# A graph network layer on one core: POOL makes a third of the slot weights that DVE made alone

## The chip, the cores and the metric

The kernel runs on one core of one Trainium2 chip. The core has five engines that run side by side and wait for each other through semaphores: PE (TensorE, matrix products into PSUM banks), DVE (VectorE), ACT (ScalarE), POOL (GpSimd) and SP (which here only issues DMAs). The metric is device time in microseconds for one execution of the whole program. Before the change the median of three runs is 542.88 us (542.65 to 543.41).

## The reference

Four residual layers over a feature matrix x (2048 x 128) and a 0/1 adjacency matrix adj (2048 x 2048, about two edges in each row). Each layer is normalised, clamped at zero and added back. The change touches layer 0, a graph attention layer with four heads:

```
h = maximum(layernorm(x), 0)
wh = (h @ weight).reshape(n, 4, 32)
e[i, j, head] = leaky_relu(logit_parent[i, head] + logit_child[j, head], 0.2)
att = softmax over j of (e where adj[i, j] > 0, else -9e15)
h_prime[i] = sum over j of att[i, j, head] * wh[j, head]
x = x + h_prime
h = maximum(layernorm(x), 0)        # input of layer 1
```

Layer 1 is a mean over neighbours, layer 2 a polynomial of adj with three terms, layer 3 a second attention. They follow layer 0 in the program and are not touched.

## The kernel before

The 2048 nodes are 16 row tiles (T) of 128. A row tile has few edges, so layer 0 first collects them. For each row tile `it`, the columns that have an edge at all are given slots: three chunks of slots (NC = 3) of 128, 128 and 64 used places. The work of one row tile ("turn `it`" below) has these steps:

- DVE, `one_hot(it)`: two comparisons build the selection matrix G (lines 1770 and 1773).
- PE, `gather(it)`: 64 products with G collect, slot by slot, the features and weights (L1203) and the edge rows (L1205) into PSUM.
- ACT, `slot_copies(it)`: two copies to SBUF, `wc` (L824) and `ATc` (L826).
- DVE, `slot_weights(it)`: for each of three chunks and four heads, one instruction that takes the larger of a row of `rows` and a scalar of `wc`, and multiplies it by `ATc` (L1787). These 12 instructions fill `zc`, the slot weights.
- PE, `slot_output(it)`: 24 matmul records (12 products) with `zc` and `wc` (L1222), then a copy by ACT to `Oc` (L833).

PE runs the row gather(0), gather(1), gather(2), output(0), gather(3), output(1) and so on: a gather is two tiles ahead of the output. DVE runs one_hot(it+1), slot_weights(it). The order on each engine is the order of the code. In every fourth turn DVE has more to do: after turn 5, 9 and 13 `finish` divides four finished tiles (L1686 to L1693), after turn 6, 10 and 14 `added` adds them to X and takes the moments for the next normalisation (L1698, L1522, L1525, L1527), and after turn 7, 11 and 15 `shift` (L1703) uses `rstd`, which POOL computes from the variance (L562, four in a row in `rstd_of(1)`, which stands after the loop over the tiles; each waits for its variance). POOL has nothing else to do in the loop.

After turn 15 ACT runs `relu` for twelve tiles (L816), then copies output 14, then PE makes output 15; with its copy begins the tail of layer 0 on DVE (L1686 and on), whose result layer 1 needs.

Of the kernel before, what the change touches and what calls it, by code (L numbers as in the profile page):

```python
# [87 lines left out]
def gnn_stack(nc, x, adj, w0, att0, w2, w3, a3, out):  # L88
    ctx = ExitStack()
    with ctx:  # L90
# [142 lines left out]
        def const(name, shape, dt=F32):  # L233
            size = 1
            for n in shape[1:]:
# [137 lines left out]
        pc_ready = sem("pc_ready")  # L373
        pc_used = sem("pc_used")
# [50 lines left out]
                  some_ready: 2, gathered: 2, w_copied: 2, e_copied: 2, pc_ready: 4,  # L425
# [69 lines left out]
        def _(sp):  # L495
# [19 lines left out]
            def by_slots():  # L515
                for it in range(T):
                    if it >= 2:
                        sp.wait_ge(pc_ready, it + 3)
                    sp.dma_start(rows[it % 2][:, :], tau[H * it:H * it + H, :].rearrange("h p -> (h p)").partition_broadcast(P)
                                 ).then_inc(rows_loaded[it % 2], 16)  # L520
                    store_rows(it)
# [21 lines left out]
        def _(pool):  # L543
# [68 lines left out]

            def over_all():
# [17 lines left out]
                pool.wait_ge(bc_bank, 48)  # L631

            def by_slots():
                for b in range(4):
                    nc.gpsimd.memset(zc[b][0:HP, NC - 1, :, :], 0.0).then_inc(zc_zero, 1)
                pool.sem_inc(diag_ready, 48)
                pool.wait_ge(zc_zero, 4)

            choose(pool, 0, by_slots, over_all)

            def rstd_group(layer, q):
                ts = slice(GT * q, GT * q + GT)
                pool.wait_ge(var_ready, NG * layer + q + 1)
                nc.gpsimd.tensor_tensor(rstd[:, ts], var[:, ts], power[:, ts], ALU.pow).then_inc(rstd_ready, 1)
# [6 lines left out]
            rstd_of(1)  # L651
# [86 lines left out]
        def _(act):  # L738
# [81 lines left out]
            def slot_copies(it, b):  # L820

                act.wait_ge(gathered, it + 3)
                act.wait_ge(pc_used, it + 1)
                nc.scalar.copy(wc[b][:, :, :].rearrange("p c w -> p (c w)"), bank[b % 2][:, 0:NC * WC]).then_inc(w_copied, 1)  # L824
                act.wait_ge(pc_ready, it + 3)
                nc.scalar.copy(ATc[b % 2][:, :, :].rearrange("p c i -> p (c i)"),  # L826
                               bank[2 + b % 2][:, 0:NC * P]).then_inc(e_copied, 1)
# [237 lines left out]
        def _(pe):  # L1065
# [148 lines left out]
            def slot_output(it, b):  # L1214

                pe.wait_ge(pc_ready, it + 5)
                pe.wait_ge(w_copied, it + 3)
# [271 lines left out]
        def _(dve):  # L1489
# [288 lines left out]
            def slot_weights(it, b):  # L1778
# [5 lines left out]
                for c in range(NC):  # L1784
# [7 lines left out]
            def by_slots():  # L1792
# [12 lines left out]
                dve.wait_ge(pc_ready, T + 4)  # L1805
                first_splits()
# [372 lines left out]
```

## Time and profile before

| | |
|---|---|
| median of 3 runs | 542.88 us (542.65 to 543.41) |
| the profiled execution | 544.14 us, span 542.3 us, so 1.8 us outside the span |
| the loop over slot tiles | from about 84 us to 207 us of the span |
| PE, DVE, ACT, POOL busy over the span | 78%, 77%, 47%, 21% |
| mean granted clock of TensorE | 0.879 |

The span is what the trace covers, from the first to the last instruction. Times below are microseconds from its start. A row of the timeline names the start, how long the row lasts, the engine, the line of the code, the operation, what it writes and reads with shapes, and how many instructions are merged in the row. In square brackets stands the time for which the engine was idle before it, and the engine and line that ended that.

### The profile page before, as it was taken

The page shows a single profiled execution, that of the slowest core. Times are in us where ns is not written, and L with a number is a line of the kernel's source. Part 1 is how long each engine was busy: PE and PEld are TensorE (multiplying, and loading weights), DVE is VectorE, ACT ScalarE, POOL GpSimd, SP SyncE. Part 2 cuts the span into 40 slices and gives each one's busy share as a digit, 9 for nine tenths or more (in the row PEclk, how much of TensorE's full clock was granted, in tenths as well). Part 3 has the DMA queues.
Part 4 walks back from the last instruction along what each step waited for, and adds up shares of the span by engine and source line. Part 5 has one row for each costly group of instructions (what it writes and reads, how often), then busy time and mean ns, then how long its engine had stood idle before and what let it go on. Part 6 is the DMA issues. An engine that isn't in the chain of part 4 may idle for free.

```text
span 542.3 us, 10314 instructions
## 1 busy us (share of the span) xinstructions
PE 420.6 (78%) x4073; PEld 384.0 (71%) x4073; DVE 416.4 (77%) x881; ACT 252.2 (47%) x343; POOL 111.8 (21%) x110
## 2 busy tenths in 40 slices
PE   0796617799898989979979989862609776889996
PEld 0696617799898986535569988842609766778996
DVE  2869987889999996976889558647999979996122
ACT  1899700111111141213546565443878757565563
POOL 2106800000101000010216435214640000001251
PEclk9996556799899987979989989985858887999999
DMA  7999003333333300000000300006551000000011
GB/s 274 387 343 341 21 7 118 117 117 118 118 116 102 131 0 1 1 1 1 1 2 1 133 1 1 0 2 197 171 177 42 1 0 1 0 1 1 1 40 39
DMA packets 13028, 42.42 MB, mean 78 GB/s; under 512 B 1263, under 2 KB 4271, under 8 KB 10799
## 3 DMA queue, kind: packets, MB, share of 16 engines
q1 hardware_dynamic: 9839, 33.28, 17.1%
q0 software_dynamic: 2160, 7.87, 4.8%
q10 hardware_dynamic: 976, 0.59, 0.4%
q8 instruction: 31, 0.51, 0.4%
q14 instruction: 22, 0.18, 0.1%
HBM read 32.24 MB, written 9.48 MB: 77 GB/s over the span
## 4 chain that ended last, share of the span: by engine, by line
PE 48%; DVE 38%; ACT 5%; issue 4%; POOL 2%; DMA 2%; DVEq 0%; ACTq 0%; POOLq 0%; SPq 0%
PE bank L1282 13%; PE bank L1203 9%; DVE near L1657 6%; PE bank L1467 5%; PE bank L1222 5%; PE bank L1457 4%; DVE Fl L2119 4%; DVE Fl L2109 3%; DVE Fl L2112 3%; PE bank L1205 3%; PE bank L1238 2%; DVE stats L1522 2%; DMA X<-in_x 2%; DVE Fl L2105 2%; DVE zc L1787 1%
## 5 line engine op out<-in xcount | busy, mean ns | idle before, releaser
L1282 PE MATMUL bank<-pcs,Ar 128*128 128x256 f32 x752 | 95.4, 289 | 7.4 <-DVEq L1554 4.1
L1282 PEld LDWEIGHTS bank<-pcs,Ar 128*128 128x128 f32 x752 | 92.9, 196 | 9.2 <-DVEq L1554 4.5
L1203 PE MATMUL bank<-whp,G 128*128 128x136 bf16 x768 | 68.6, 236 | 11.8 <-DVE G L1773 11.8
L649 POOL CAST Ar<-AT 128x2048 fp32r<-128x2048 bf16 x24 | 46.4, 1945 | 151.6 <-PE bank L1467 93.7
L1457 PE MATMUL bank<-ident,Fl 128*128 128x128 f32 x240 | 41.1, 302 | 46.5 <-DVE Fl L2119 35.5
L1203 PEld LDWEIGHTS bank<-whp,G 128*128 128x128 bf16 x768 | 60.0, 106 | 12.5 <-issue 7.9
L1467 PE MATMUL bank<-XW,aT 128*128 128x128 f32 x480 | 67.6, 289 | 0.0
L1457 PEld LDWEIGHTS bank<-ident,Fl 128*128 128x128 f32 x240 | 31.7, 157 | 48.7 <-DVE Fl L2119 37.3
L1467 PEld LDWEIGHTS bank<-XW,aT 128*128 128x128 f32 x480 | 63.1, 206 | 0.0
L1787 DVE SCALAR_TENSOR_TENSOR zc<-rows,wc,ATc 128x128 f32<-128x128 f32 (+1 forms) x192 | 53.6, 349 | 9.1 <-ACT wc L824 5.6
L1205 PE MATMUL bank<-AT,G 128*128 (+1 forms) x256 | 59.1, 231 | 0.0
L1013 ACT ACTIVATE aT<-bank 128x512 f32<-128x512 f32 x60 | 35.0, 595 | 34.7 <-PE bank L1457 34.7
L1222 PE MATMUL bank<-wc,zc 128*128 128x33 f32 x384 | 47.6, 284 | 2.3 <-ACT Oc L833 2.3
L1222 PEld LDWEIGHTS bank<-wc,zc 128*128 128x128 f32 x384 | 46.6, 201 | 2.5 <-issue 2.5
L824 ACT COPY wc<-bank 128x408 f32<-128x408 f32 x16 | 8.0, 499 | 83.6 <-PE bank L1205 83.6
L1238 PE MATMUL bank<-pcs,A 128*128 128x385 bf16 x256 | 46.6, 345 | 0.0
L877 ACT CAST Ar<-AT 128x2048 fp32r<-128x2048 bf16 x24 | 45.5, 1905 | 0.0
L1082 PE MATMUL bank<-identb,A 128*128 128x128 bf16 x256 | 24.1, 268 | 24.9 <-ACT A L750 17.2
L1238 PEld LDWEIGHTS bank<-pcs,A 128*128 128x128 bf16 x256 | 26.3, 103 | 19.6 <-issue 4.2
L1082 PEld LDWEIGHTS bank<-identb,A 128*128 128x128 bf16 x256 | 20.9, 122 | 26.1 <-issue 19.6
L562 POOL TENSOR_TENSOR rstd<-var,power 128x4 f32<-128x4 f32 x8 | 11.4, 1429 | 131.4 <-DVE var L1527 131.4
L889 ACT COPY accs<-bank 128x256 f32<-128x256 f32 x48 | 17.8, 374 | 41.6 <-PE bank L1282 41.5
(259 smaller groups left out, 722.0 us busy)
## 6 DMA issues: line engine op xcount, KB each, us to landing
a<-in_adj SPq DMA_DIRECT2D x16, 1024.0 KB, 5.9
at_rows<-AT SPq DMA_DIRECT2D x16, 512.0 KB, 4.5
rows<-tau SPq DMA_DIRECT2D x16, 256.0 KB, 3.5
OH<-lo_rows SPq DMA_DIRECT2D x1, 1728.0 KB, 6.5
out<-X SPq DMA_DIRECT2D x4, 256.0 KB, 2.2
AT<-at_rows,idx POOLq DMA_INDIRECT x15, 5.1
W<-in_L_gnn_W ACTq DMA_DIRECT2D x1, 192.0 KB, 6.2
attB<-in_L_gnn_att_weight ACTq DMA_DIRECT2D x1, 128.0 KB, 5.2
```

Of the source, the lines that this page charges most:

```text
L649: nc.gpsimd.tensor_copy(Ar[t % 4][:, :, :], AT[:, :, t * P:t * P + P]).then_inc(ar_even, 1)
L877: nc.scalar.copy(Ar[t % 4][:, :, :], AT[:, :, t * P:t * P + P]).then_inc(ar_odd, 1)
L1013: nc.scalar.activation(aT[n % 2][:, BANK * c:BANK * c + BANK], bank[c][:, :], ACT.Exp).then_inc(aT_ready, 1)
L1082: last = nc.tensor.transpose(bankb[2 * (it % 2) + grp][:, P * k:P * k + P], A[:, it, P * jt:P * jt + P], identb[:, :])
L1203: nc.tensor.matmul(bank[b % 2][:, WC * c:WC * c + WC], G[b % 2][:, jt, :], whp[:, jt, k, :], start=jt == first and k == 0, stop=jt == end ...
L1205: last = nc.tensor.matmul(bank[2 + b % 2][:, P * c:P * c + P], G[b % 2][:, jt, :], AT[:, jt, bass.ds(it * P, P)], start=jt == first, stop= ...
L1222: last = nc.tensor.matmul(bank[7][:, F1 * h:F1 * h + F1], zc[b][:, c, h, :], wc[b][:, c, F1 * h:F1 * h + F1], start=c == 0, stop=c == NC - 1)
L1238: last = nc.tensor.matmul(bank[b][:, 0:PC], A[:, kt, t * P:t * P + P], pcs[:, kt, 0:PC], start=kt == 0, stop=kt == T - 1)
L1282: last = nc.tensor.matmul(bank[WIDE[number][t % 3]][:, 0:2 * D], Ar[t % 4][:, kt, :], pieces[:, kt, :], start=kt == 0, stop=kt == tiles - 1)
L1457: last = nc.tensor.transpose(bank[c][:, P * k:P * k + P], Fl[n % 3][:, BANK * c + P * k:BANK * c + P * k + P], ident[:, :])
L1467: last = nc.tensor.matmul(bank[4 + n % 2][:, 0:D], aT[n % 2][:, BANK * c + P * k:BANK * c + P * k + P], XW[:, 4 * c + k, 0:D], start=c == ...
L1787: last = nc.vector.scalar_tensor_tensor(zc[b][ps, c, h, :], rows[b % 2][ps, P * h:P * h + P], wc[b][ps, c, H * F1 + h:H * F1 + h + 1], ATc ...
```

## The change

DVE's `slot_weights` leaves out chunk 0: eight instructions a turn instead of twelve. POOL makes chunk 0 in five: four `tensor_scalar` (128x128, the larger of `rows` and a scalar of `wc`), and, after a wait for the last of these, one `tensor_tensor` over all four heads (128x512) that multiplies by `ATc`. POOL waits for what DVE waits for: both copies by ACT, the load of `rows`, and the output of four turns before. A new semaphore `share_ready` says that POOL's part is done. PE waits for it before output(it), ACT before it writes an `ATc` again, SP before it loads `rows` again, DVE once before `first_splits`. Three of POOL's four `rstd` steps of layer 1 move into the loop, behind its part of turns 7, 11 and 15.

```diff
+                for it in range(T):
+                    b, c = it % 4, 0
+                    pool.wait_ge(w_copied, it + 3)
+                    pool.wait_ge(e_copied, it + 3)
+                    pool.wait_ge(rows_loaded[it % 2], 16 * (it // 2) + 16)
+                    pool.wait_ge(pc_used, it + 1)
+                    for h in range(H):
+                        last = nc.gpsimd.tensor_scalar(
+                            zc[b][:, c, h, :], rows[b % 2][:, P * h:P * h + P],
+                            wc[b][:, c, H * F1 + h:H * F1 + h + 1], None, ALU.max)
+                    last.then_inc(larger_ready, 1)
+                    pool.wait_ge(larger_ready, it + 1)
+                    last = nc.gpsimd.tensor_tensor(
+                        zc[b][:, c, :, :], zc[b][:, c, :, :],
+                        ATc[b % 2][:, c, :].unsqueeze(1).to_broadcast([P, H, P]), ALU.mult)
+                    last.then_inc(share_ready, 1)
+                    pool.wait_ge(share_ready, it + 5)
+                    if it >= 7 and it % GT == 3:
+                        rstd_group(1, (it - 7) // GT)
...
-            rstd_of(1)
+            rstd_group(1, NG - 1)
...
@@ slot_copies, ACT
                 act.wait_ge(pc_ready, it + 3)
+                act.wait_ge(share_ready, it + 3)
...
@@ slot_output, PE
                 pe.wait_ge(pc_ready, it + 5)
+                pe.wait_ge(share_ready, it + 5)
...
@@ slot_weights, DVE
-                for c in range(NC):
+                for c in range(1, NC):
```

POOL's own row before, at the loop: the four memsets of `zc`, then the end of the branch, then the four `rstd` steps of layer 1.

```order
L635 MEMSET zc_93 64x512
L635 MEMSET zc_94 64x512
L635 MEMSET zc_95 64x512
L635 MEMSET zc_96 64x512
L442 UNCONDITIONAL_BRANCH
L562 TENSOR_TENSOR rstd<-var,power 128x4 x4
```

The same place now, from turn 6 to turn 8:

```order
L655 TENSOR_SCALAR zc_95<-rows_103,wc_99 128x128 x4
L660 TENSOR_TENSOR zc_95<-zc_95,ATc_101 128x512
L655 TENSOR_SCALAR zc_96<-rows_104,wc_100 128x128 x4
L660 TENSOR_TENSOR zc_96<-zc_96,ATc_102 128x512
L619 TENSOR_TENSOR rstd<-var,power 128x4
L655 TENSOR_SCALAR zc_93<-rows_103,wc_97 128x128 x4
L660 TENSOR_TENSOR zc_93<-zc_93,ATc_101 128x512
```

The `rstd` step of group 0, which stood behind nothing but its own wait, now stands behind POOL's part of turn 7.

DVE's row before, from turn 6 to turn 7:

```order
L1787 SCALAR_TENSOR_TENSOR zc_95<-rows_103,wc_99,ATc_101 128x128 x8
L1787 SCALAR_TENSOR_TENSOR zc_95<-rows_103,wc_99,ATc_101 64x128 x4
L1698 TENSOR_TENSOR X<-X,Oc 128x512
L1522 BN_STATS stats<-X 128x6 x4
L1525 BN_AGGR mv<-stats 128x2 x4
L1527 TENSOR_SCALAR var<-mv 128x4
L1770 TENSOR_TENSOR G_91<-iota,slotb 128x1664
L1773 TENSOR_TENSOR G_91<-iota,slotb 128x384
L1787 SCALAR_TENSOR_TENSOR zc_96<-rows_104,wc_100,ATc_102 128x128 x8
L1787 SCALAR_TENSOR_TENSOR zc_96<-rows_104,wc_100,ATc_102 64x128 x4
L1703 SCALAR_TENSOR_TENSOR var<-mv,rstd 128x4
```

And now:

```order
L1813 SCALAR_TENSOR_TENSOR zc_95<-rows_103,wc_99,ATc_101 128x128 x4
L1813 SCALAR_TENSOR_TENSOR zc_95<-rows_103,wc_99,ATc_101 64x128 x4
L1724 TENSOR_TENSOR X<-X,Oc 128x512
L1548 BN_STATS stats<-X 128x6 x4
L1551 BN_AGGR mv<-stats 128x2 x4
L1553 TENSOR_SCALAR var<-mv 128x4
L1796 TENSOR_TENSOR G_91<-iota,slotb 128x1664
L1799 TENSOR_TENSOR G_91<-iota,slotb 128x384
L1813 SCALAR_TENSOR_TENSOR zc_96<-rows_104,wc_100,ATc_102 128x128 x4
L1813 SCALAR_TENSOR_TENSOR zc_96<-rows_104,wc_100,ATc_102 64x128 x4
L1729 SCALAR_TENSOR_TENSOR var<-mv,rstd 128x4
```

Nothing on DVE changes place: four of the twelve weight instructions of each turn are gone.

## Rows read from the trace of the kernel before

**Rows 1.** Busy time in two stretches; columns as in the first row.
```profile
core 0: us, PE busy (x) PEld busy (x) DVE busy (x) ACT busy (x) POOL busy (x), PEclk, DMA share, GB/s
104.40:132.90 28.50, 28.34 (x379) 28.23 (x376) 25.13 (x64) 5.48 (x14) 0.00 (x0) 1.00 0.34 117
140.90:146.40 5.50, 5.50 (x66) 5.50 (x66) 5.44 (x15) 0.00 (x0) 0.15 (x1) 0.69 0.20 64
```

**Rows 2.** Who waited for whom, 91.6 to 198.4: total, times, longest.
```profile
PE bank L1203 <- DVE G L1773: 6.9, 6, 3.5
DVE zc L1787 <- ACT wc L824: 5.6, 6, 2.0
```

**Rows 3.** Timeline of PE: outputs, and gathers that it waited for.
```profile
97.95 0.52 PE L1203 MATMUL bank<-whp,G 128*128 128x136 bf16 x3 [3.54 <-DVE G L1773]
...
110.76 2.82 PE L1222 MATMUL bank<-wc,zc 128*128 128x33 f32 x24
...
117.15 2.82 PE L1222 MATMUL bank<-wc,zc 128*128 128x33 f32 x24
...
136.67 2.82 PE L1222 MATMUL bank<-wc,zc 128*128 128x33 f32 x24
140.90 0.34 PE L1203 MATMUL bank<-whp,G 128*128 128x136 bf16 x3 [1.41 <-DVE G L1773]
146.26 2.82 PE L1222 MATMUL bank<-wc,zc 128*128 128x33 f32 x24
```

**Rows 4.** Timeline of DVE, turn 4 and the start of turn 5.
```profile
118.39 3.37 DVE L1787 SCALAR_TENSOR_TENSOR zc<-rows,wc,ATc 128x128 f32<-128x128 f32 x12 [0.62 <-ACT wc L824]
121.79 1.89 DVE L1770 TENSOR_TENSOR G<-iota,slotb 128x1664 bf16<-128x1664 bf16 x1
...
124.70 3.36 DVE L1787 SCALAR_TENSOR_TENSOR zc<-rows,wc,ATc 128x128 f32<-128x128 f32 x12 [0.56 <-ACT wc L824]
```

**Rows 5.** Timeline of DVE and POOL where a G meets an rstd step.
```profile
138.30 1.89 DVE L1770 TENSOR_TENSOR G<-iota,slotb 128x1664 bf16<-128x1664 bf16 x1
138.48 2.58 POOL L562 TENSOR_TENSOR rstd<-var,power 128x4 f32<-128x4 f32 x1 [56.49 <-DVE var L1527]
140.10 0.55 DVE L1773 TENSOR_TENSOR G<-iota,slotb 128x384 bf16<-128x384 bf16 x1
140.58 1.13 DVE L1787 SCALAR_TENSOR_TENSOR zc<-rows,wc,ATc 128x128 f32<-128x128 f32 x4
...
195.00 2.55 DVE L1787 SCALAR_TENSOR_TENSOR zc<-rows,wc,ATc 128x128 f32<-128x128 f32 x9
195.07 1.15 POOL L562 TENSOR_TENSOR rstd<-var,power 128x4 f32<-128x4 f32 x1 [24.90 <-DVE var L1527]
```

**Rows 6.** Timeline of DVE and POOL in layer 2, additions beside casts.
```profile
321.26 1.91 POOL L649 CAST Ar<-AT 128x2048 fp32r<-128x2048 bf16 x1
322.68 1.03 DVE L1558 TENSOR_TENSOR sg<-accs 128x512 f32<-128x512 f32 x1 [4.90 <-ACT accs L889]
323.86 0.69 DVE L1966 TENSOR_TENSOR sg<-sg,ys 128x512 f32<-128x512 f32 x1
324.22 2.09 POOL L649 CAST Ar<-AT 128x2048 fp32r<-128x2048 bf16 x1 [1.05 <-PE bank L1282]
324.58 2.26 DVE L1967 TENSOR_TENSOR X<-X,sg 128x512 f32<-128x512 f32 x1
```

**Rows 7.** POOL's groups by form over the whole program.
```profile
L606 POOL CAST whp<-rest 128x544 bf16<-128x544 f32 x8 | 5.1, 640 | 0.5
L594 POOL TENSOR_TENSOR rest<-WX,vcol 128x528 f32<-128x528 f32 x4 | 4.3, 1077 | 0.2
L556 POOL CAST identb<-ident 128x128 bf16<-128x128 f32 x1 | 0.3, 285 | 0.1
```

**Rows 8.** Durations of the rstd steps: least, median, longest.
```profile
L562 POOL TENSOR_TENSOR rstd<-var,power x8: 1009/1042/2587, 11.7 to 211.7; 128x4 f32<-128x4 f32 x8
```

**Rows 9.** Timeline of ACT, relu for twelve tiles.
```profile
196.29 4.72 ACT L816 ACTIVATE h<-X,var,rstd 128x128 f32<-128x128 f32 x12
```

More of the change, by code:

```diff
@@ L373, in gnn_stack @@
         pc_ready = sem("pc_ready")
+        share_ready = sem("share_ready")
+        larger_ready = sem("larger_ready")
         pc_used = sem("pc_used")
@@ L424, in gnn_stack @@
         CREDIT = {uv_free: 2, p_free: 2, oT_ready: 4, o_turned: 2, o_kept: 2, at_copied[0]: 2, at_copied[1]: 2, mm_copied: 2,
-                  some_ready: 2, gathered: 2, w_copied: 2, e_copied: 2, pc_ready: 4,
+                  some_ready: 2, gathered: 2, w_copied: 2, e_copied: 2, pc_ready: 4, share_ready: 4,
                   acc_used: 2,
@@ L518, in by_slots @@
                         sp.wait_ge(pc_ready, it + 3)
+                        sp.wait_ge(share_ready, it + 3)
                     sp.dma_start(rows[it % 2][:, :], tau[H * it:H * it + H, :].rearrange("h p -> (h p)").partition_broadcast(P)
@@ L611, in _, with rstd_group @@
                     pool.wait_ge(pieces0_ready, count)
+            def rstd_group(layer, q):
+                ts = slice(GT * q, GT * q + GT)
+                pool.wait_ge(var_ready, NG * layer + q + 1)
+                nc.gpsimd.tensor_tensor(rstd[:, ts], var[:, ts], power[:, ts], ALU.pow).then_inc(rstd_ready, 1)
             def over_all():
@@ L631, in over_all @@
                 pool.wait_ge(bc_bank, 48)
+                for q in range(NG - 1):
+                    rstd_group(1, q)
             def by_slots():
@@ L637, in by_slots @@
                 pool.wait_ge(zc_zero, 4)
+                for it in range(T):
[17 more added lines that the diff above has]
+                        rstd_group(1, (it - 7) // GT)
             choose(pool, 0, by_slots, over_all)
[L641 to L644, printed above, removed]
             def even_tile(t, done):
@@ L1805, in by_slots @@
                 dve.wait_ge(pc_ready, T + 4)
+                dve.wait_ge(share_ready, T + 4)
                 first_splits()
```

## The prediction

> **What bounds the kernel now.** I read the busy times by stretch first [rows 1]. In the steady part of the slot loop (104.4 to 132.9) PE is busy for 28.34 of 28.50 us at a granted clock of 1.00, DVE for 25.13, POOL for nothing. So there PE bounds and DVE follows with a little room. Two outputs in a row start 6.39 us apart (110.76 and 117.15) [rows 3]. DVE's turn lasts as long (118.39 to 124.70), but 0.56 us of it is a wait for ACT's copy, so its work takes 5.75: twelve weights in 3.4 us, G in the rest [rows 4]. The list of waits says the same from both sides: DVE waits 5.6 us in six places for ACT, PE waits 6.9 us in six places for G [rows 2].
>
> PE's waits tell where DVE is the one that paces. The long one at the start, 3.54 us before 97.95, is for G of tile 2, which DVE makes behind the weights of tile 0. The next long one, 1.41 us before 140.90, is for G of tile 8 [rows 3]: there `finish` and `added` stand in DVE's row. The outputs around it start 9.59 us apart (136.67, 146.26), 3.2 more than a steady turn. Half of that is clock: over the 5.5 us from 140.9 the mean granted clock was 0.69 [rows 1], which is 3.4 us at 1.2 GHz in place of 2.4 (2 x 0.31 x 5.5) and 1.7 us of work lost, just after PE had been idle. The same pattern comes back every four turns.
>
> **What is removed.** Four of DVE's twelve weight instructions in a turn. Four of them in a row take 1.13 us, the last one 0.34, so they start 0.263 us apart [rows 5]; the four cost 4 x 0.263 = 1.05 us a turn, 16.8 us over 16 turns. If that were all, DVE would be below PE everywhere.
>
> **What is added, by itself.** POOL's five instructions. The product is close to a row we have: 128x528 in f32 with a broadcast operand took 1.077 us [rows 7], so 512 take about 1.05. A `tensor_scalar` with a scalar from SBUF is not in the trace. From below it is bounded by the cast of the same size, 0.285 us. From above I use the two-input product: the casts of 128 and 544 give 0.285 and 0.640, so 0.18 us is fixed and 0.00085 us goes to each element; the product has 1.077 - 0.18 = 0.90 for 528, or 0.22 for 128, which makes 0.40. I take 0.33: one tensor input like the cast, and one small read more. POOL's part is then 4 x 0.33 + 0.08 + 1.05 = 2.4 us after ACT's copy, with DVE's eight at 2.2. PE wants it only behind the next gather, so POOL's own length is hidden even at 0.40.
>
> **What is added, for DVE.** The two engines do not run freely beside each other. In layer 2 an addition of two SBUF tensors on DVE, 0.69 us when undisturbed (the one at 323.86), took 2.26 beside a cast on POOL. The cast ended at 326.31; the addition ended at 326.84, so its 0.69 us began at 326.15, 0.15 before the cast's end. The one at 322.68 took 1.03 and began in the same way 0.15 before the end of its cast [rows 6]. The other way round, the rstd step at 138.48, 1.01 us when undisturbed [rows 8], took 2.58: it waited for G, to about 140.05 [rows 5]. Both G and all of DVE's weight instructions read two SBUF tensors, and all five new POOL instructions read SBUF. So each keeps the other out, and the question is for how long.
>
> A POOL instruction keeps DVE out for its duration less 0.15 us: 0.90 for the product, 0.18 for a `tensor_scalar`. A small gap is open between two weight instructions of DVE: the rstd step at 195.07 came 0.07 after one had started, took 1.15, so it waited 0.14 and ran from 195.21, and the next weight at 195.26 was not delayed [rows 5]. That is 0.05 us that POOL can use without harm. The price to DVE is 4 x (0.18 - 0.05) + (0.90 - 0.05) = 1.37 us a turn, against 1.05 saved: 0.32 us more a turn, not less. With 0.285 for the `tensor_scalar` it is 1.19 (0.14 more); with 0.40 it is 1.65 (0.60 more).
>
> The Trainium skill, page "SBUF — State Buffer", section "Who interferes with whom", states this rule: a VectorE instruction with two SBUF inputs contends with a GpSimd instruction that reads SBUF, and whoever comes second is blocked until the first is done. Rows 5 and 6 agree in kind. It also says that the pair is held for the whole instruction; there the rstd step speaks against it: it lasted until 141.06, and the second G at 140.10 and the weights at 140.58 ran beside it one close behind the other. By the page's sentence DVE would lose each POOL instruction in full, which is the first rival below.
>
> **Which turns count.** In most turns the extra 0.32 goes into DVE's wait of 0.56. It reaches PE where G is awaited with no wait of DVE in between: behind the weights of turn 0 (G of tile 2), of turns 5 and 6, 9 and 10, and 13. Six turns x 0.32 = 1.9 us. Turns 14 and 15 are covered by ACT, which needs 4.72 us for twelve relus [rows 9]: eight of them run before `shift` of group 2 is needed. The moved rstd steps cost nothing where POOL is through with its part of the turn when DVE ends its weights; if POOL is behind, up to 1.0 us each. The four memsets, the branch and the last rstd step are the same. The added waits of PE, ACT and SP are for POOL's part of the same turn (PE) or two turns back (ACT and SP), done before they ask. Behind ACT's wait stands the copy of `ATc`, behind that both engines' next turn, so it would cost at once, but it has a turn and a half of room.
>
> **The sum.** 544.14 for the profiled execution + 1.9 = 546.0. That execution lies 1.3 above the median of the runs, so for the median 542.88 + 1.9 = 544.8 us. For this case alone, with a `tensor_scalar` between 0.285 and 0.40, the extra is 0.8 to 3.6 us; a half-clock stretch more or less is 1.7 us. That makes 542.0 to 548.2.
>
> **Rivals.**
>
> *Held for nearly the full duration, no use of the gaps or slow handing over* (slower). The price per turn is 4 x 0.28 + 1.0 - 1.05 = about 1.1 us. Then the 0.56 of room is used up in every turn: 6 x 1.1 + 10 x 0.5 = 11.6, less 1.6 that falls beside `added`, whose eight statistics instructions read one tensor: 10 us, 552.9. For it: in rows 6 the block is nearly the whole cast, and the zc instructions are many and short, so the port changes hands ten times a turn. Against it: no row shows a cost of handing over.
>
> *POOL behind in its row* (slower). If each `tensor_scalar` loses a round against DVE, or meets a G (1.74 us), POOL ends its part late, and three `shift` wait for rstd behind the product: 3 x 1.0 on top of 1.9, 547.8. For it: POOL has the rstd step now in the same row. Against it: in the turns with `shift` DVE itself is late.
>
> *The contention is real but smaller than the saving* (faster). POOL's four `tensor_scalar` of turns 7, 11 and 15 run beside the statistics, or take 0.25; DVE gains 0.2 us a turn, PE's wait before 140.90 shrinks and with it the half-clock stretch goes: 0.2 x 6 + 1.7 = 2.9 us, 540.
>
> *The two engines run side by side* (faster). DVE gains the full 1.05: PE's waits for G of about 6.9 us nearly vanish, a half-clock stretch of 1.7 with them, less 2.5 that stay at the start (of the 3.54 only 1.05 goes): 6.1 us, 536.8. It would need rows 5 and 6 not to hold for these instructions. I see no reason for it.
>
> **How the numbers follow.** 0.48 for the forecast, 0.18 for the full hold, 0.12 for POOL behind, 0.16 for the smaller contention, 0.06 for side by side. What a measurement here can tell is about 0.2%, 1.1 us, so "same" is 541.8 to 544.0. The forecast's own range lies 0.20 in "same", 0.28 above. The smaller contention gives 0.13 to faster and 0.03 to same. Faster 0.19, same 0.23, slower 0.58. For 8 in 10 I go from 540.3, leaving out below it mainly the last rival and part of the one before, to 551.5, leaving out part of the full hold.
>
> **What would show it.** In the profile after: the eight weights of a turn last not 2.2 us but 3 or more, with one of them near 1.1 us long (the product) and others above 0.34. A `tensor_scalar` on POOL lasts about 0.33 alone and more beside DVE; the product 1.05 alone, and up to 2.8 where it meets G. PE still waits for G before the gathers of tiles 2, 8 and 12, somewhat longer. The loop ends about 2 us later, at 208.5, and all after it is shifted alike. The forecast is wrong if DVE's eight take 2.2 us beside POOL, if steady turns grow beyond 6.39 us, or if PE's waits name POOL.

## The result: 1.4% slower, and the profile after

The changed kernel takes 550.44 us (median of 4 runs, 547.84 to 551.74) against 542.76 for the kernel before in the same rounds. The ratio is 1.0141, with a 95% interval of 1.0113 to 1.0170: 7.7 us slower, where 1.9 were forecast. The profiled execution of after took 547.84 us, the fastest of its four, and 3.7 more than the profiled one of before. So the trace shows about half of the difference, which has to be kept in mind below. Ratios leave out executions more than 1.5% above the fastest of their kernel: none here, one of ten in the run of the first and the fourth together, four of ten in that of the product alone.

Busy time over the whole program, kernel after (microseconds, share of the span, instructions):

```profile
PE 422.2 (77%) x4073; PEld 385.0 (71%) x4073; DVE 413.2 (76%) x817; ACT 252.3 (46%) x343; POOL 197.1 (36%) x190
```

DVE has 64 instructions fewer, which by the prediction's 0.263 us apiece are 16.8 us. Its busy time is only 3.2 us less than the 416.4 of before. A DVE instruction that is held up once it has started counts as busy, as the 1.397 in the rows below does, so most of the rest came back as standing still. POOL went from 111.8 to 197.1: 85.3 us in 16 turns, 5.3 a turn, where the prediction had 2.4.

POOL's and DVE's instructions of one line, kernel after (least, median and longest duration in ns, first and last start):

```profile
L655 POOL TENSOR_SCALAR zc<-rows,wc x64: 592/705/2706, 92.0 to 199.8; 128x128 f32<-128x128 f32 x64
L660 POOL TENSOR_TENSOR zc<-zc,ATc x16: 1261/1268/2880, 97.2 to 200.8; 128x512 f32<-128x512 f32 x16
L1813 DVE SCALAR_TENSOR_TENSOR zc<-rows,wc,ATc x128: 337/352/1397, 91.6 to 199.9; 128x128 f32<-128x128 f32 x64, 64x128 f32<-64x128 f32 x64
```

The maximum is never shorter than 0.592 us, above the upper bound of 0.40 that the prediction set. The longest of DVE's weights took 1.397, 1.05 more than the median; an experiment below with the product alone shows that it is the product that does this.

Stretches of the slot loop (columns as in rows 1). The first two rows are of after: a piece in which PE bounds, and the whole way from output 0 to output 13. The third is that same way in before.

```profile
104.00:128.00 24.00, 24.00 (x340) 24.00 (x340) 21.81 (x43) 4.03 (x11) 23.27 (x21) 1.00 0.38 130
101.94:196.54 94.60, 90.02 (x1148) 89.44 (x1145) 84.14 (x182) 14.94 (x39) 77.59 (x70) 0.93 0.32 110
```

```profile
104.37:193.27 88.90, 85.52 (x1148) 85.02 (x1145) 82.81 (x224) 14.94 (x39) 5.16 (x2) 0.98 0.32 109
```

Where PE bounds, nothing is lost: PE is still full at a clock of 1.00. But POOL now is full as well, 23.27 of 24.00 us. Over the whole way after takes 5.7 us more. PE stands still for 1.2 of them (4.58 us against 3.38), and for the other 4.5 it works, on the same 1148 matmuls, at a mean granted clock of 0.93 in place of 0.98. So most of what the trace loses here is not PE's waits but the slower clock that follows some of them: in after it was 0.50 (1.2 GHz) from 131.5 to 136.7 and from 147.6 to 151.0, each time just after a wait for G.

The timeline of DVE and POOL in a steady turn of after (start, duration, engine, line, operation; in brackets the idle time before and what ended it):

```profile
109.58 3.36 DVE L1813 SCALAR_TENSOR_TENSOR zc<-rows,wc,ATc 128x128 f32<-128x128 f32 x8 [0.73 <-ACT ATc L851]
109.90 1.43 POOL L660 TENSOR_TENSOR zc<-zc,ATc 128x512 f32<-128x512 f32 x1
111.42 4.87 POOL L655 TENSOR_SCALAR zc<-rows,wc 128x128 f32<-128x128 f32 x4
112.98 1.89 DVE L1796 TENSOR_TENSOR G<-iota,slotb 128x1664 bf16<-128x1664 bf16 x1
114.78 0.55 DVE L1799 TENSOR_TENSOR G<-iota,slotb 128x384 bf16<-128x384 bf16 x1
```

DVE's eight weights take 3.36 us, as long as its twelve did in [rows 4]. POOL's row is late: the product that runs beside these weights stands ahead of the turn's maxima in its row, so it belongs to the turn before, and the maxima that follow run beside G and take 4.87 us for four. POOL hardly ever waits here: its part of a turn, stretched by DVE, fills the turn of 6.39 us. The eight weights and the two G together take 5.75 us of DVE, as much as all of its work did before, so the 1.05 saved is just eaten by the product. In turn 5 it is worse, because the late product of turn 4 meets the weights and that of turn 5 meets `finish`, whose last instruction takes 1.66 in place of 0.69:

```profile
122.27 3.37 DVE L1813 SCALAR_TENSOR_TENSOR zc<-rows,wc,ATc 128x128 f32<-128x128 f32 x8 [0.56 <-ACT ATc L851]
127.24 1.27 POOL L660 TENSOR_TENSOR zc<-zc,ATc 128x512 f32<-128x512 f32 x1
127.39 1.66 DVE L1719 TENSOR_TENSOR Oc<-Oc,tcol 128x512 f32<-128x512 f32 x1
```

Who waited for whom in the slot loop of after (total, times, longest):

```profile
DVE var L1729 <- POOL rstd L619: 8.6, 3, 3.2
PE bank L1228 <- DVE G L1799: 7.0, 7, 2.5
```

The first row is new: in before DVE never waited for an rstd step in this loop. The second is the 6.9 us of [rows 2] almost unchanged, but in seven places instead of six, and the places differ: the first wait has shrunk from 3.54 to 2.47, and the rest have grown from 3.4 to 4.6. This is what such a wait does, in the turn where the first one falls (DVE and POOL, after):

```profile
139.34 2.38 DVE L1813 SCALAR_TENSOR_TENSOR zc<-rows,wc,ATc 128x128 f32<-128x128 f32 x8
139.44 2.94 POOL L655 TENSOR_SCALAR zc<-rows,wc 128x128 f32<-128x128 f32 x4 [4.94 <-ACT wc L848]
142.47 1.27 POOL L660 TENSOR_TENSOR zc<-zc,ATc 128x512 f32<-128x512 f32 x1
143.82 1.04 POOL L619 TENSOR_TENSOR rstd<-var,power 128x4 f32<-128x4 f32 x1
144.89 0.16 DVE L1729 SCALAR_TENSOR_TENSOR var<-mv,rstd 128x4 f32<-128x4 f32 x1 [3.17 <-POOL rstd L619]
145.01 1.89 DVE L1796 TENSOR_TENSOR G<-iota,slotb 128x1664 bf16<-128x1664 bf16 x1
```

DVE is through with its weights at 141.72 and does nothing until the rstd step ends behind POOL's maxima and product. The next G starts 3.17 us late. PE waits for it, as it did for the G behind turn 5:

```profile
127.48 2.82 PE L1248 MATMUL bank<-wc,zc 128*128 128x33 f32 x24
131.55 0.52 PE L1228 MATMUL bank<-whp,G 128*128 128x136 bf16 x3 [1.25 <-DVE G L1799]
138.04 2.82 PE L1248 MATMUL bank<-wc,zc 128*128 128x33 f32 x24
144.43 2.82 PE L1248 MATMUL bank<-wc,zc 128*128 128x33 f32 x24
147.61 0.50 PE L1228 MATMUL bank<-whp,G 128*128 128x136 bf16 x3 [0.36 <-DVE G L1799]
152.94 2.82 PE L1248 MATMUL bank<-wc,zc 128*128 128x33 f32 x24
```

(PE's timeline, after.) The outputs stand 6.39 us apart up to 127.48, then 10.56, 6.39 and 8.51. The step of 10.56 ends before any of the moved rstd steps. Before had 6.75 and 9.59 there, so the 10.56 and 6.39 are together only 0.6 us longer. The 8.51, behind the first wait for rstd, stands for 6.39, and holds 0.36 us of waiting and 1.76 of slower clock. Summed up from output 0 to output 15, the three steps behind waits for rstd are 4.0 us longer than in before (8.51, 7.48 and 5.52 for 6.39, 6.38 and 4.78), and those of the turns with `finish` and `added` 2.5, nearly all of it in one, 9.34 for 6.76 behind turn 13. The gain at the start was 2.4 us in this trace: the first output came at 101.9, against 104.4 before. In the trace of the next experiment, whose instructions are the same up to there, it came at 103.1. The last one came 4.0 us later than before, 205.3 against 201.3, and behind the loop both traces run alike.

### The profile page after: what moved, and what is told of

Same layout as the page of the kernel before. It is cut to its first block, busy times and chain, and to the rows that moved or that the text cites. A ratio compares the mean times of both kernels' runs of the same rounds, so it can differ in the third digit from the quotient of the medians.

```text
span 546.1 us, 10405 instructions
## 1 busy us (share of the span) xinstructions
PE 422.2 (77%) x4073; PEld 385.0 (71%) x4073; DVE 413.2 (76%) x817; ACT 252.3 (46%) x343; POOL 197.1 (36%) x190
## 4 chain that ended last, share of the span: by engine, by line
PE 42%; DVE 41%; issue 6%; POOL 4%; ACT 4%; DMA 2%; DVEq 0%; ACTq 0%; POOLq 0%; SPq 0%
PE bank L1308 13%; PE bank L1228 8%; DVE near L1683 6%; DVE Fl L2136 5%; PE bank L1493 4%; DVE Fl L2146 4%; DVE Fl L2139 3%; PE bank L1248 3%; PE bank L1483 3%; PE bank L1264 2%; PE bank L1230 2%; DVE Fl L2132 2%; DMA X<-in_x 2%; POOL rstd L619 2%; DVE G L1796 1%
## 5 line engine op out<-in xcount | busy, mean ns | idle before, releaser
L1308 PE MATMUL bank<-pcs,Ar 128*128 128x256 f32 x752 | 93.8, 286 | 7.4 <-DVEq L1580 4.1
L1308 PEld LDWEIGHTS bank<-pcs,Ar 128*128 128x128 f32 x752 | 91.2, 193 | 9.2 <-DVEq L1580 4.5
L1228 PE MATMUL bank<-whp,G 128*128 128x136 bf16 x768 | 71.4, 240 | 12.1 <-DVE G L1799 12.1
L655 POOL TENSOR_SCALAR zc<-rows,wc 128x128 f32<-128x128 f32 x64 | 65.1, 1031 | 27.2 <-ACT ATc L851 13.5
L1228 PEld LDWEIGHTS bank<-whp,G 128*128 128x128 bf16 x768 | 61.9, 108 | 12.9 <-issue 7.2
L1230 PE MATMUL bank<-AT,G 128*128 (+1 forms) x256 | 60.3, 236 | 0.0
L1813 DVE SCALAR_TENSOR_TENSOR zc<-rows,wc,ATc 128x128 f32<-128x128 f32 (+1 forms) x128 | 46.0, 420 | 7.7 <-ACT ATc L851 5.6
```

What stands on the lines that cost most here:

```text
L655: last = nc.gpsimd.tensor_scalar(zc[b][:, c, h, :], rows[b % 2][:, P * h:P * h + P], wc[b][:, c, H * F1 + h:H * F1 + h + 1], None, ALU.max)
L1228: nc.tensor.matmul(bank[b % 2][:, WC * c:WC * c + WC], G[b % 2][:, jt, :], whp[:, jt, k, :], start=jt == first and k == 0, stop=jt == end ...
L1230: last = nc.tensor.matmul(bank[2 + b % 2][:, P * c:P * c + P], G[b % 2][:, jt, :], AT[:, jt, bass.ds(it * P, P)], start=jt == first, stop= ...
L1308: last = nc.tensor.matmul(bank[WIDE[number][t % 3]][:, 0:2 * D], Ar[t % 4][:, kt, :], pieces[:, kt, :], start=kt == 0, stop=kt == tiles - 1)
L1813: last = nc.vector.scalar_tensor_tensor(zc[b][ps, c, h, :], rows[b % 2][ps, P * h:P * h + P], wc[b][ps, c, H * F1 + h:H * F1 + h + 1], ATc ...
```

## The experiments

Ratios are against the kernel before, run beside it on the same chip, with 95% intervals.

**The rstd step ahead of POOL's part.** All else as in the changed kernel.

```diff
                 for it in range(...):
+                    if it >= 7 and it % GT == 3:
+                        rstd_group(1, (it - 7) // GT)
                     ...five instructions of the slot chunk...
-                    if it >= 7 and it % GT == 3:
-                        rstd_group(1, (it - 7) // GT)
```

> The kernel after, with one change: POOL's rstd step of turns 7, 11 and 15 stands ahead of POOL's part of that turn, not behind it. In the profile after, DVE's shift waited 8.6 us in three places for rstd, behind four maxes and a product on POOL. Theory A (POOL is behind in its row, and this is the larger part of the loss): the three waits go to under 1 us, and the time falls by 4 to 8 us, to 543 to 546. Theory B (the shared access of DVE and POOL is the larger part): the waits go, but what DVE then waits for is POOL's part or G, and the time falls by at most 2 us, to 548.5 or more.

Measured: 546.33 us, ratio 1.0076 (1.0042 to 1.0111). Of the 1.41%, 0.65% went, 3.5 us; taken from the two intervals, it can be anything from about 0.2% to 1.1%. The wait of `var` for `rstd` is gone from the loop (DVE and POOL, same turn as above):

```profile
136.61 2.54 POOL L619 TENSOR_TENSOR rstd<-var,power 128x4 f32<-128x4 f32 x1 [0.54 <-DVE var L1553]
138.64 2.44 DVE L1813 SCALAR_TENSOR_TENSOR zc<-rows,wc,ATc 128x128 f32<-128x128 f32 x8
141.12 0.16 DVE L1729 SCALAR_TENSOR_TENSOR var<-mv,rstd 128x4 f32<-128x4 f32 x1
```

So this is one cause, by the medians about half of the loss. The two traces can't be subtracted from each other for it, as they already differ in the turns ahead of the first moved rstd step, where the instructions are the same. The rest of the loss lies in POOL's part itself. Here is an earlier turn of this kernel, in which POOL is not late:

```profile
104.23 2.59 DVE L1813 SCALAR_TENSOR_TENSOR zc<-rows,wc,ATc 128x128 f32<-128x128 f32 x8 [0.78 <-ACT wc L848]
104.38 2.82 POOL L657 TENSOR_SCALAR zc<-rows,wc 128x128 f32<-128x128 f32 x4 [3.75 <-ACT wc L848]
107.29 2.58 POOL L662 TENSOR_TENSOR zc<-zc,ATc 128x512 f32<-128x512 f32 x1
108.66 1.62 DVE L1799 TENSOR_TENSOR G<-iota,slotb 128x384 bf16<-128x384 bf16 x1
```

The eight weights take 2.59 us beside the maxima. The product meets the first G, waits for it, and then holds up the second one, which takes 1.62 instead of 0.55. From 104.23 to 110.28 DVE needs 6.05 us, against 5.75 in [rows 4]: 0.30 more, the 0.32 of the prediction. Where POOL is late, as in the steady turn above, it is 0.0 more. The difference begins at the first meeting. The first four maxima, in after and then in this kernel:

```profile
92.03 5.05 POOL L655 TENSOR_SCALAR zc<-rows,wc 128x128 f32<-128x128 f32 x4 [10.14 <-ACT ATc L851]
```

```profile
91.05 2.42 POOL L657 TENSOR_SCALAR zc<-rows,wc 128x128 f32<-128x128 f32 x4 [9.57 <-ACT ATc L851]
```

In after they ran into a G, and POOL stayed late up to turn 5, where both products of 122.75 and 127.24 fell into one turn of DVE. Here only one did, and the step between outputs there was 8.63 us in place of 10.56. So with the same instructions up to that point, the two executions differ by 1.9 us.

**POOL's five instructions left out.** The first slot chunk of `zc` is zeroed once and the semaphore raised alone, so the weights of this chunk are missing from the output. DVE keeps its eight.

```diff
-                    ...four tensor_scalar, wait, tensor_tensor of the first chunk...
+                    pool.sem_inc(share_ready, 1)
```

> The kernel after without POOL's five instructions: chunk 0 of the slot weights is left out (it stays zero), POOL only passes the semaphore on and does its rstd steps. This is the saving on DVE by itself. If DVE paced only where its G was awaited, as the prediction had it, the time is 5 to 7 us below before, 536 to 538, and steady turns stay at 6.39 us. If more of the loop hangs on DVE, it is below 535. The difference to the kernel after is then what POOL's part costs in all, 12 to 14 us.

Measured: 536.56 us, ratio 0.990 (0.9846 to 0.9953), 5.4 us faster. That is what the saving on DVE is worth by itself. PE's waits for G shrink from 6.9 us in six places to

```profile
PE bank L1221 <- DVE G L1792: 1.7, 1, 1.7
```

(waits of the loop), all of it at the start: from output 0 to output 13, 83.04 us, the outputs stand 6.39 us apart and the granted clock is 1.00. So POOL's part, with the rstd steps that it delays, costs 2.4%, some 13 us.

**Both make it.** DVE makes all twelve weights again, and POOL does its five instructions as in the changed kernel, into a tile that nothing reads.

```diff
-                 for c in range(1, NC):
+                 for c in range(NC):          # DVE
...
-                            zc[b][:, c, h, :], rows...      # POOL
+                            scratch[:, h, :], rows...
```

> DVE makes all three chunks as before, and POOL makes chunk 0 too, into a scratch tensor, with every wait and the rstd steps as in the kernel after. Nothing is saved, so this is the cost of POOL's part in all. Theory A (POOL behind in its row): about 3 x 3 us for shift and little else, 551 to 554. Theory B (shared access): each turn costs DVE 1.0 us for the product and 0.4 for four maxes, so DVE needs 7.2 us a turn, above PE's 6.39, and steady turns grow to about 7.2: 560 or more.

Measured: 561.36 us, ratio 1.0362 (1.0293 to 1.0432). DVE's twelve weights in a turn, with POOL's product beside them (timeline):

```profile
113.02 4.68 DVE L1814 SCALAR_TENSOR_TENSOR zc<-rows,wc,ATc 128x128 f32<-128x128 f32 x12
115.48 1.27 POOL L661 TENSOR_TENSOR scratch<-scratch,ATc 128x512 f32<-128x512 f32 x1
```

4.68 against 3.37 before: POOL's part costs DVE 1.3 us a turn, and there is no room for it. PE and ACT could still wait for POOL's part in this kernel, but in the loop neither its trace nor that of after has a wait of PE or ACT for POOL. So the price is paid on DVE.

**DVE's weights read the copy's source in PSUM.** Then each has one tensor in SBUF and one in PSUM.

```diff
-                            ..., ATc[b % 2][ps, c, :], ALU.max, ALU.mult)
+                            ..., bank[2 + b % 2][ps, P * c:P * c + P], ALU.max, ALU.mult)
```

> The kernel after, but DVE's slot weights read the edge rows from the PSUM bank in place of ATc in SBUF, so each of them reads one SBUF tensor only (G still reads two). If two SBUF tensors on DVE are what meets POOL, the DVE instruction beside POOL's product no longer takes 1.36 us but about 0.41 (PSUM costs some 0.06 each), the maxes on POOL take about 0.59 beside the weights and not up to 0.92, DVE's eight take 2.6 us in place of 3.4, and the time falls by 2 to 6 us to 544 to 548. If something else blocks, all these stay as in the kernel after and the time is the same or 1 us longer.

Measured: 546.22 us, ratio 1.0068 (1.0019 to 1.0118), with the rstd steps still behind POOL's part. DVE and POOL in a steady turn:

```profile
109.83 2.30 DVE L1813 SCALAR_TENSOR_TENSOR zc<-rows,wc,bank 128x128 f32<-128x128 f32 x8 [0.71 <-ACT wc L848]
109.99 2.32 POOL L655 TENSOR_SCALAR zc<-rows,wc 128x128 f32<-128x128 f32 x4 [1.28 <-ACT wc L848]
112.40 2.80 POOL L660 TENSOR_TENSOR zc<-zc,ATc 128x512 f32<-128x512 f32 x1
113.98 1.63 DVE L1799 TENSOR_TENSOR G<-iota,slotb 128x384 bf16<-128x384 bf16 x1
```

The weights and the maxima now run beside each other at full speed on both engines. The exclusion stands where DVE still reads two SBUF tensors; in this turn that is G: the product lasts 2.80, and the second G 1.63. The price has moved rather than gone.

**The first and the fourth together.**

> Both earlier changes together: rstd ahead of POOL's part in turns 7, 11 and 15, and DVE's slot weights read the edge rows from PSUM. Apart they gave ratios of 1.0076 and 1.0068 to before, where the kernel after has 1.0141. If the waits for rstd and the shared access are two separate losses, together they give about 1.000: 541 to 545. What is left then is G, which still reads two SBUF tensors and keeps a max of POOL waiting for up to 2 us. If they are one and the same loss (POOL is late, by whatever), it stays at 545 to 547.

Measured: 544.34 us, ratio 1.0038 (1.0004 to 1.0073). The product still meets G.

**G's constant from PSUM too.** As the last, and one more matmul at the start puts `iota` into a free bank, which both G instructions read.

```diff
+            nc.tensor.matmul(bank[6][:, 0:P], onesb[:, :], tri[:, :], start=True, stop=True)
...
-                nc.vector.tensor_tensor(G[b % 2][:, 0:JW, :], iota[:, :]...
+                nc.vector.tensor_tensor(G[b % 2][:, 0:JW, :], bank[6][:, 0:P]...
```

> As the run with both changes, and G reads its iota from a PSUM bank too, so that in the loop only finish and added still have instructions with two SBUF tensors. If shared access is the whole rest of the loss, POOL's maxes last 0.59 and its product 1.27 throughout, DVE waits for nothing but ACT, steady turns are PE's 6.39 and PE's waits for G nearly vanish: 535 to 539, near the run without POOL's part (536.6) and faster than both kernels. If POOL and DVE are also kept apart when DVE reads one SBUF tensor only, DVE and POOL rows stay stretched and the time is 542 or more.

Measured: 542.38 us, ratio 0.9985 (0.9955 to 1.0016): the loss is gone, but no gain is told apart. This falls short of what was expected. DVE and POOL in a steady turn:

```profile
113.83 2.31 DVE L1814 SCALAR_TENSOR_TENSOR zc<-rows,wc,bank 128x128 f32<-128x128 f32 x8 [1.68 <-ACT wc L848]
113.98 2.32 POOL L657 TENSOR_SCALAR zc<-rows,wc 128x128 f32<-128x128 f32 x4 [2.69 <-ACT wc L848]
116.16 1.89 DVE L1797 TENSOR_TENSOR G<-bank,slotb 128x1664 bf16<-128x1664 f32 x1
116.39 1.27 POOL L662 TENSOR_TENSOR zc<-zc,ATc 128x512 f32<-128x512 f32 x1
117.97 0.55 DVE L1800 TENSOR_TENSOR G<-bank,slotb 128x384 bf16<-128x384 f32 x1
```

and POOL's two groups by form over the loop (busy, mean ns, idle before):

```profile
L657 POOL TENSOR_SCALAR zc<-rows,wc 128x128 f32<-128x128 f32 x64 | 37.2, 598 | 39.8 <-ACT wc L848 27.4 <-ACT ATc L851 12.4
L662 POOL TENSOR_TENSOR zc<-zc,ATc 128x512 f32<-128x512 f32 x16 | 20.3, 1268 | 1.3
```

Not one of the 80 is stretched, and G takes what it took: with one of DVE's two operands out of SBUF the meeting costs nothing on either engine. So the shared access of two SBUF operands is the mechanism. It also shows where it is left. `finish` still reads two SBUF tensors, and in turns 5, 9 and 13 it meets the product; in turn 5:

```profile
122.69 2.24 DVE L1716 SCALAR_TENSOR_TENSOR Oc<-wsum,tcol,Oc 128x132 f32<-128x132 f32 x4
122.70 1.26 POOL L662 TENSOR_TENSOR zc<-zc,ATc 128x512 f32<-128x512 f32 x1
```

The four take 1.16 in the kernel before. The 1.1 us makes the next G late in just the turns in which DVE paces: PE waits for G five times there, 1.6 us together, and outputs stand up to 7.0 us apart. The expectation had named this rest and not priced it.

**Only the maxima, and only the product.** Both on the kernel with rstd first. The one leaves the product out; the other leaves the four maxima out and lets the product read `rows`. Either way the weights of the first chunk aren't the reference's.

> The kernel with rstd ahead of POOL's part, without the product: chunk 0 of the slot weights lacks its multiplication. This prices the four maxes alone. If a max costs DVE only a short read (some 0.1 us each, as the profile after shows: weights 0.36 apart in place of 0.26), DVE's eight take 2.5 us, and the time is near that without POOL's part, 536 to 539. If a max holds DVE for its whole length beyond 0.15, four of them cost 4 x 0.44 = 1.8 us a turn and the time stays above 543.

> The kernel with rstd ahead of POOL's part, without the four maxes: the product reads rows directly, so chunk 0 lacks the larger-of step. This prices the product alone. In the profile after the DVE instruction beside it takes 1.36 in place of 0.35, so it costs DVE 1.0 us a turn, what four weights would have cost (1.05). If the product is the main price, the time is 541 to 545, near before and above the run with the maxes only. If the maxes are, it is 536 to 539.

Measured: 538.78 us, ratio 0.9905 (0.9871 to 0.9939), and 548.35 us, ratio 1.0059 (1.0014 to 1.0104). The ten executions of the product alone lie between 542.68 and 554.26, and their median is 0.9% above that of before, so its ratio is the lower estimate. The maxima alone leave the saving as it was (0.990 without them). The product alone costs it all. In the trace of the maxima alone the eight weights take

```profile
109.68 2.60 DVE L1808 SCALAR_TENSOR_TENSOR zc<-rows,wc,ATc 128x128 f32<-128x128 f32 x8 [1.49 <-ACT wc L843]
109.83 2.83 POOL L657 TENSOR_SCALAR zc<-rows,wc 128x128 f32<-128x128 f32 x4 [3.65 <-ACT wc L843]
```

0.30 us more than the 2.30 beside an undisturbed POOL, and with the product alone

```profile
104.76 3.33 DVE L1807 SCALAR_TENSOR_TENSOR zc<-rows,wc,ATc 128x128 f32<-128x128 f32 x8 [1.98 <-ACT wc L842]
104.89 1.35 POOL L656 TENSOR_TENSOR zc<-rows,ATc 128x512 f32<-128x512 f32 x1 [7.14 <-ACT ATc L845]
```

1.03 more. So the maxima leave DVE most of the 1.05 us that it saves in a turn, and the product takes it. In the turns in which PE bounds either fits into DVE's wait; in those in which DVE paces it counts.

**The PSUM version without POOL's part**, to see what reading from PSUM costs; the first chunk's weights are missing from the output again.

> The kernel that reads edge rows and iota from PSUM, with POOL's five instructions left out (chunk 0 of the slot weights stays zero). It says what POOL's part still costs there: that kernel measured 0.9985 of before, the one without POOL's part and without PSUM reads 0.990. If PSUM reads are what holds it up, this run stays at about 0.998, 541 to 543. If it is still POOL's product beside finish and added, this run gives 0.988 to 0.992, 536 to 539.

Measured: 538.72 us, ratio 0.993 (0.9906 to 0.9954). Reading from PSUM costs at most a few tenths of a per cent (0.990 without it, the intervals overlap). POOL's part costs 0.55% even in the PSUM version (taken from the two intervals, about 0.2% to 0.9%). The traces show where: from output 0 to output 13 this kernel needs 83.11 us and the one with POOL's part 85.45, and the 2.3 us between them lie in the turns with `finish` and `added`. Here, with no product to meet, those four instructions of `finish` take 1.16 again (124.50).

**The product in four.** One instruction for each head, 128 elements each, to see whether the number of instructions or of elements sets the price.

```diff
-                    last = nc.gpsimd.tensor_tensor(zc[b][:, c, :, :], ...broadcast of H...)
+                    for h in range(H):
+                        last = nc.gpsimd.tensor_tensor(zc[b][:, c, h, :], zc[b][:, c, h, :],
+                                                       ATc[b % 2][:, c, :], ALU.mult)
```

> The kernel with rstd ahead of POOL's part, with POOL's product of 128x512 made as four of 128x128. The same elements are read, in four shorter holds. If what a product costs DVE is the time in which it reads (about 1.0 us for 512 elements), four cost the same 1.0 and the time stays near 1.0076 of before. If each product holds DVE for its duration less 0.15, with some 0.6 us each as the maxes have, they cost 1.8 us a turn and the time rises to 1.02 or more. If a short hold falls in DVE's own gaps, as the maxes' do, the price drops and the time falls to 0.995 to 1.003. POOL's own part grows by about 1.3 us a turn in every case.

Measured: 545.81 us, ratio 1.0062 (1.0039 to 1.0084), the same as with one product (1.0076). POOL's time by form rises from 1592 ns for one in the kernel with rstd first to

```profile
L663 POOL TENSOR_TENSOR zc<-zc,ATc 128x128 f32<-128x128 f32 x64 | 39.4, 645 | 1.3
```

2.6 us for four, and it makes no difference to the whole. In the steady turns it does make one to DVE (timeline):

```profile
108.40 0.81 DVE L1799 TENSOR_TENSOR G<-iota,slotb 128x384 bf16<-128x384 bf16 x1
```

The second G lasts 0.81, where behind one product it lasted 1.62: the price there falls from 1.07 us to 0.26. In turn 5 `finish` takes 1.77 in place of 2.18. So the four short products cost DVE less in these turns than the long one. That the whole gains nothing fits with the room that DVE has there; it wasn't taken apart further.

**POOL's share only where DVE paces.** In turns 0, 5, 6, 9, 10, 13 and 14 POOL makes the first chunk, in the others DVE makes all three. Once on the PSUM version, once on the one with rstd first.

```diff
+SHARED = (0, 5, 6, 9, 10, 13, 14)
...
+                    if it not in SHARED:
+                        pool.sem_inc(share_ready, 1)
+                        continue
...
-                 for c in range(1, NC):
+                 for c in range(1 if it in SHARED else 0, NC):
```

> The kernel that reads edge rows and iota from PSUM, with POOL's share only in the turns whose G is awaited by PE (0, 5, 6, 9, 10, 13, 14); DVE makes all three chunks in the other nine, where it has 0.56 us of room. If the relief in those turns is what counts and POOL's product costs in all of them, this is faster than the kernel with the share in every turn (0.9985) and faster than before: 0.990 to 0.996, 538 to 541. If POOL's part costs in the awaited turns as much as it saves, because its product meets finish and added there, it is 0.998 to 1.002.

> The kernel with rstd ahead of POOL's part and all operands in SBUF, with POOL's share only in turns 0, 5, 6, 9, 10, 13 and 14. In these turns one product costs DVE 1.0 us and saves it 1.05, so nothing is gained there; in the other nine the maxes and products are gone, which cost room only. So 0.998 to 1.004 if the product's price falls on the turn it belongs to. If the loss of the kernel with the share everywhere (1.0076) comes from POOL running late into the next turns, this one gains more: 0.993 to 0.997.

Measured: 541.52 us, ratio 0.9956 (0.9917 to 0.9996), and 541.74 us, ratio 0.9985 (0.9968 to 1.0001). The first is the only kernel with all of the work done whose interval lies below 1, by 0.04%, which among so many kernels is a weak sign of a gain; it beats the changed one by some 1.9%. The second stands where the PSUM version with POOL in every turn stands (0.9985 both). So either repair alone removes the loss, and the runs don't rank them.

## Why the prediction was right in direction and too small

**The forecast and its ranges.** The forecast was 544.8 us, with 542.0 to 548.2 for this case, and 550.44 was measured. Only the wide range, 540.3 to 551.5, holds it, and that one reached so high for another rival, the full hold. So the direction follows from a mechanism that the runs bear out, but that the number lies inside a range at all is in part luck.

**The bound: right.** PE's steady turns stayed at 6.39 us, and DVE follows. Without POOL's part the time falls by 5.4 us, near the 6.1 of the rival in which the engines run side by side.

**"Which turns count": in part wrong.** A loss of 0.32 us was put on the G of tile 2, behind turn 0; there PE's wait shrank by 1.1 us instead. The wait for the G of tile 8, 1.41 us, is gone, and the G of tile 7, behind `finish`, is awaited for 1.25, because two late products fell into turn 5. Where POOL was in time, with rstd first, DVE needed 8.42 us from the weights of turn 5 to the end of the next G, against 8.17 before: 0.25 more, near the 0.32. In after it was 9.23.

**The clock: named, not carried on.** The prediction read that half of the long step before was clock, and gave one half-clock stretch more or less to the range. It also said that the same pattern comes back every four turns; in before it doesn't, as the step from 165.78 to 173.74 is 7.96 us at a granted clock of 1.00, with the same wait of 1.4. In the changed kernel the slower clock makes 4.5 of the 5.7 us that the trace loses between output 0 and output 13.

**The exclusion of DVE and POOL: right, and shown.** Taking one of DVE's two SBUF operands away makes POOL's instructions run at their own 0.598 and 1.268 us and DVE's at theirs. The prediction leant here on rows 5 and 6 and on the Trainium skill, "SBUF — State Buffer", section "Who interferes with whom", whose condition of two SBUF inputs these runs bear out. That page's statement that the pair is held for the whole instruction is roughly borne out by the product (1.27 us long, 1.03 to 1.07 lost on DVE), but not by the maxima: 0.6 us long each, they cost the eight weights 0.30 us in all.

**The cost of a `tensor_scalar`: missed.** It was taken as 0.33 and bounded above by 0.40; it is 0.598 alone, in the mean of the 64 that nothing stretched. The failing step is the upper bound: it went by the part of a two-input product that grows with the elements, and left out that the fixed part can differ from that of a cast. The product itself, taken as 1.05 after a form of 528 elements at 1.077, took 1.27. Both have a broadcast operand; what makes the difference was not tried. Another two-input form of POOL in the kernel before, 128x544 without a broadcast, stood at 1.22, nearer to it.

**The price to DVE in a turn: right in sum by luck, wrong in its parts.** Said: 0.52 for the maxima and 0.85 for the product, 1.37. Measured: 0.30 and 1.07, again 1.37. Two errors cancelled. The rule was the duration less 0.15, less 0.05 of gap; with the durations as measured, 0.598 and 1.27, it gives 1.59 for the maxima and 1.07 for the product, 2.66. It holds for the product and is five times too high for the maxima, whose durations had been taken too short. The sum of 1.37 is what was seen; with 1.05 saved that is the 0.30 more seen in the turn at 104.23. But it holds only in turns where POOL is in time. In the steady turns of the changed kernel POOL is late, its maxima run beside G and wait themselves, and DVE pays only for the product, what it had saved.

**"POOL's own length is hidden": missed, and this led to the larger error.** Undisturbed it is 3.68 us (113.98 to 117.66 in the run with G from PSUM), not 2.4, and stretched by DVE it fills the turn: 23.27 of 24.00 us. Then POOL comes late to everything in its row.

**"The moved rstd steps cost nothing where POOL is through": its condition failed.** The rival "POOL behind in its row" named this mechanism with 3 x 1.0 us and a chance of 0.12. DVE waited three times, 8.6 us together, 3.2 at most, and the rstd steps ahead of POOL's part give back 0.65%, 3.5 us. The rival's time, 547.8, lies about as far below the measured one as the 552.9 of the full hold lies above it, so the number chooses neither; the three waits do. The prediction's argument against it, that DVE itself is late in those turns, missed that the maxima and the product both stand ahead of the step.

**What is not settled.** The rstd steps account for about 3.5 of the 7.7 us by the medians, and for 4.0 by the steps between outputs in the trace of after. With them ahead about 4.1 are left. The product is the larger part of these: without it, with the maxima alone, the time is 1.7% lower. What the 1.9 us of the forecast would be among them can't be read off, as the late POOL of the profiled execution changes what each turn pays. With rstd first, the profiled execution took 542.59 us, and six others of the same kernel 545.63 to 550.42, four of them at nearly the same mean granted clock (0.876 to 0.878). The PSUM version was profiled at 539.61 and has its median at 542.38. The kernels without a product don't show this: profiled 538.08 and median 538.78 for the maxima alone. Nor do all with one: DVE's weights from PSUM alone took 545.91 when profiled, with a median of 546.22, and POOL in some turns, all in SBUF, 543.46 with a median of 541.74. So in most kernels with the product, but not in all, the trace is of a quick execution, by some 2 to 4 us. That product and G meet differently from one execution to the next is seen once above, where it was worth 1.9 us; that this makes the 3 us was not shown. How much of the 7.7 us is clock is known for the profiled pair alone.

## What to carry to other kernels

Before moving work from DVE to POOL, count the SBUF operands of what DVE runs meanwhile. Here there were two, and a move that freed 1.05 us on DVE gave up to 1.37 back, most of it for one long product. Reading one of them from PSUM, or using POOL only in the turns in which DVE is the one that paces, took the loss away; a gain over the kernel before is barely shown for both together (0.9956, up to 0.9996) and not for either alone. And an engine that receives work is also late for the small steps that others await from it: put these ahead of the new work in its row, and price the new instructions by a row of their own form, or leave the upper bound wide. And where a bounding engine's waits are short, look at the granted clock behind them: here it cost more than the waits.

## What the runs showed of the hardware

- A POOL `tensor_scalar` with a scalar from SBUF over 128x128 f32 took 0.598 us in the mean undisturbed, twice the 0.285 of a cast of that size. A product of 128x512 with a broadcast operand took 1.268 in the mean; four of 128x128 in its place took 0.645 each in the mean, stretches by DVE included.
- A DVE weight with one operand in PSUM took 0.343 us in the mean, a G of 1664 elements 1.892: no more than with both in SBUF (0.345 and 1.890 in the kernel before), although the constant was f32 there in place of bf16.
- A product of POOL that came while the first G ran waited for it to end and then held up the second: 1.07 us on a G that lasts 0.55. The maxima and the rstd step that came in the same place (111.42 in after, 136.61 with rstd first) waited as well, but left the second G at 0.55.
- A wait of PE for G of 1.25 us was followed by a granted clock of 0.50 for 5.2 us, and one of 0.36 us by 0.50 for 3.4 us. A wait of 1.40 us in before, ahead of 170.00, was followed by none: the clock stayed at 1.00.
